# A decoder's last sums moved to TensorE, with identity products in TensorE's gaps

## The chip, the cores and the metric

The kernel runs on one core of one Trainium2 chip. The metric is the device time of the launch in microseconds (us), the median of three runs. All arithmetic is in float32 but for a few small operands. A profile of one further execution gives the instructions of each engine and, as the "granted clock", at which of its two levels TensorE ran: 1.00 is 2.4 GHz, 0.50 is 1.2 GHz.

## What is computed

A decoder of two layers on x [32, 64, 128] (2048 tokens of 128 features) and a context of the same shape. Each step is `x = layernorm(x + step(x))`:

1. self attention with 8 pairs of heads (a softmax minus lambda times a second one, a norm per head, a projection);
2. cross attention with 16 heads against the context;
3. first experts: 8 experts of 128x128 with SiLU, the two best by a softmax gate, mixed and projected;
4. an attention of 16 heads of 64 over the other axis (32 positions attend to each other, for each of 64 places);
5. a linear step from x and from the sum of the context;
6. last experts: norm with gamma and beta, a router with temperature 1.5, the two best of 8 experts (128 to 512, SiLU, 512 to 128), then

```python
        out = jnp.einsum('bte,betd->btd', wdense, y)
        return out + res
```

so that a token's last result is layernorm(res + out + res'), which the kernel computes as the layernorm of `x_res + p0 * taken0 + p1 * taken1`, where taken0 and taken1 are the rows of the token's two experts, p0 and p1 its two weights, and x_res the residual.

## The kernel before, in words

Tokens are handled in NT = 16 tiles of 128. There are four blocks, one after the other, with a barrier of all engines between them; inside a block each engine runs its own hand-written program, and the engines meet at semaphores. `in_steps` and `pipelined` set the order: a list of parts with a lag each, and step i issues part(i + lag) of each in the listed order. Each engine, and each DMA queue (SP's, ACT's, POOL's), works strictly in its own order.

**Pair attentions** (`pair_attentions`, both layers, N = 32 tiles in 32 + 9 steps). The last steps, i from N = 32 on, are a drain: only parts with a negative lag are left. On TensorE these are, in this order, gate (lag -6, L277), back (-5, a 128x128 transpose, L271), project (-3, L257) and heads_t (-2, L264). What joins them is a ring: back -> ScalarE copies the transpose (L426, feature_major) -> ScalarE's Ln and Exp for the root of the next tile (L375, L377; the same in-order engine) -> GpSimd scales the next tile (L461) -> TensorE's next back. The score bank psum[:, 3] is free by then.

**First experts** (`first_experts`). TensorE begins with the folding products (L684: 32 products of 64 rows, 128x128, of weights of the next block), ScalarE copies them out (L693, 8 copies of 128x512), and ScalarE's program then goes to the exponent of the gate (L501) and, after a table load, to the SiLU of the experts (L595). TensorE's next work is experts(0) (L561, L562). VectorE needs the exponent for the gate's weights, and mixes each tile with 8 operations. In the drain, the last four tiles, TensorE has mixed_t (L571), combine (L577) and back (a transpose, L582), each behind VectorE's and GpSimd's norm of a tile. The rest is `pipelined` with back at lag -3.

**Sequence attention, linear step and routing** (`sequence_linear`). It begins with forms (L775, blocks of four products, each copied out by ScalarE or VectorE), for the first tile four blocks and for the second one before the first scores (L783, L791). It ends with the scatter of tokens by expert, an indirect DMA by GpSimd (L1084).

**Last experts** (`last_experts`; it shares the block with the step before). SLOTS = 39 slots of 128 tokens, each with one expert's weights: transpose (L1191), 4 products to the hidden layer (L1198), SiLU (L1236), 4 products back (L1210), a copy (L1292), and an indirect DMA of the rows to DRAM (`results`, L1321). TensorE runs 26 products of the identity with itself (IDLE_PRODUCTS, L1184) while it waits for the routing. After the last slot:

- SP waits until all rows are in DRAM and issues 8 DMAs of 256 KB (L1178), two for each group of GROUP = 4 tiles, into `taken`.
- VectorE, for each group: 4 times `part_sum = taken0 * p0 + x_res` (L1303), 4 times `y = taken1 * p1 + part_sum` (L1307), 4 times bn_stats (L1311), 4 times bn_aggr (L1314).
- GpSimd, for each group: 4 small operations for 1/sqrt(variance + eps) and the shift (L1327 to L1333).
- ScalarE: y * rstd + shift for each of the 4 tiles (L1242) into `yout`.
- `outputs` (L1145): one DMA of 64 KB for each tile, even tiles on SP's queue, odd ones on ACT's. Its two sides are

```python
engine.dma_start(out_dram[:, 4 * t:4 * t + 4, :].rearrange("s p d -> p s d"), yout[:, t, :])
```

so that the destination's slowest dimension is 4 (p), then 32 (s) rows of 512 bytes, and the source has 128 partitions.

## Time and profile before

| | us |
|---|---|
| three runs | 543.64, 546.8, 543.63 |
| their median | 543.64 |
| the profiled execution's own time | 544.87 |
| its span, first to last instruction | 543.1 |
| busy: PE / DVE / ACT / POOL | 478.7 / 371.1 / 279.1 / 210.4 |
| mean granted clock of TensorE | 0.936 |

The profile numbers each instruction by the line of the kernel. PE is TensorE's matmuls, PEld its weight loads, DVE VectorE, ACT ScalarE, POOL GpSimd, SP the engine that issues DMAs. A float32 product of TensorE stands as two records, a float32 transpose as one; "x8" in a row of L1198 is thus four products. "[0.81 <-POOL ...]" is idle time of the engine before the instruction and who ended it. The time of a launch lies about 1.8 us above the span of the profile (544.87 against 543.1), and the median of the runs 1.23 us below the profiled execution's time.

### The profile page before, as it was taken

What the parts mean: (1) busy time and instruction counts of PE and PEld (TensorE: products, weight loads), DVE (VectorE), ACT (ScalarE), POOL (GpSimd) and SP (SyncE); (2) the same over time, 40 slices, a digit from 0 to 9 for tenths busy, and PEclk for the clock granted to TensorE, in tenths of its full rate; (3) what the DMA queues carried; (4) which work ended last, traced back from release to release, by engine and by line L of the source; (5) the groups of instructions that cost most, each with busy time, mean ns of one, the idle gap of its engine ahead of it and who ended that gap; (6) DMA issues with size and microseconds to landing.
All of it is one profiled execution on the core that took longest, in us unless ns stands there. A gap on an engine that the chain in (4) does not pass through costs nothing.

```text
span 543.1 us, 16833 instructions
## 1 busy us (share of the span) xinstructions
PE 478.7 (88%) x5774; PEld 381.3 (70%) x5774; DVE 371.1 (68%) x1155; ACT 279.1 (51%) x699; POOL 210.4 (39%) x317
## 2 busy tenths in 40 slices
PE   4999999999968999949999999999996789999900
PEld 2777778788756444437887887887774689999900
DVE  3788888787744888854667888888896724444354
ACT  2899999888845444423434544553543223333213
POOL 3356666655321222222111343244233514455523
PEclk9999999999976999968999999999999689999955
DMA  6564556100000000000000000000000177777352
GB/s 186 171 174 120 198 216 241 61 4 4 4 2 1 1 1 0 0 1 1 2 1 1 12 12 21 11 12 21 10 13 19 47 199 209 209 204 211 97 165 77
DMA packets 26798, 39.87 MB, mean 73 GB/s; under 512 B 3568, under 2 KB 17520, under 8 KB 26720
## 3 DMA queue, kind: packets, MB, share of 16 engines
q1 hardware_dynamic: 17776, 23.42, 13.2%
q10 hardware_dynamic: 6672, 10.75, 7.6%
q0 software_dynamic: 2272, 4.67, 2.5%
q8 instruction: 48, 0.79, 0.7%
q14 instruction: 30, 0.25, 0.1%
HBM read 24.12 MB, written 14.70 MB: 71 GB/s over the span
## 4 chain that ended last, share of the span: by engine, by line
PE 45%; DVE 4%; DMA 3%; issue 1%; POOL 1%; ACT 1%; SPq 0%; POOLq 0%; ACTq 0%; DVEq 0%
PE bank L775 11%; PE bank L835 11%; PE bank L1210 7%; PE bank L1198 6%; PE bank L803 3%; PE bank L791 3%; PE bank L823 1%; DMA wide<-results 1%; PE bank L1191 1%; DMA ffn_xs<-sorted 1%; PE bank L819 1%; DVE wide L1303 1%; DVE wide L1307 1%; DVE ffn_stats L1311 0%; PE bank L828 0%
## 5 line engine op out<-in xcount | busy, mean ns | idle before, releaser
L775 PE MATMUL bank<-seq_xg,fold_form 128*128 128x128 f32 x512 | 70.8, 286 | 1.4 <-POOL seq_xg L1057 1.2
L775 PEld LDWEIGHTS bank<-seq_xg,fold_form 128*128 128x128 f32 x512 | 65.2, 201 | 5.9 <-issue 4.4
L835 PE MATMUL bank<-fold_mix,wide 128*128 128x128 f32 x512 | 60.8, 277 | 0.0
L835 PEld LDWEIGHTS bank<-fold_mix,wide 128*128 128x128 f32 x512 | 58.4, 192 | 0.0
L1321 POOL DMA_INDIRECT results<-ffn_ys,ffn_target x39 | 37.3, 958 | 48.3 <-DVE ffn_ys L1292 47.1
L1236 ACT ACTIVATE ffn_hid<-bank 128x512 f32<-128x512 f32 x39 | 23.3, 598 | 60.8 <-PE bank L1198 60.8
L1198 PE MATMUL bank<-ffn_xst,fold_wt 128*128 128x128 f32 x312 | 42.3, 279 | 1.2 <-DVE ffn_xst L1284 1.2
L1210 PE MATMUL bank<-last_w,ffn_hid 128*128 x312 | 42.8, 281 | 0.0
L1077 POOL TENSOR_TENSOR res_b<-seq_normed,seq_context 128x128 f32<-128x128 f32 x16 | 7.2, 452 | 88.7 <-DVE seq_normed L925 88.7
L302 DVE TENSOR_REDUCE pair_top<-bank 128x16 f32<-128x1024 f32 x32 | 38.5, 1202 | 3.5 <-PE bank L196 3.2
L308 DVE TENSOR_TENSOR pair_score<-bank,pair_top 128x1024 f32<-128x1024 f32 x32 | 39.2, 1224 | 1.1
L1198 PEld LDWEIGHTS bank<-ffn_xst,fold_wt 128*128 128x128 f32 x312 | 38.8, 195 | 1.5 <-issue 1.5
L1210 PEld LDWEIGHTS bank<-last_w,ffn_hid 128*128 128x128 f32 x312 | 38.6, 195 | 1.0 <-issue 0.2
L1084 POOL DMA_INDIRECT sorted<-rows,seq_slot x32 | 31.8, 995 | 18.2 <-issue 17.9
L1284 DVE TENSOR_SCALAR ffn_xst<-bank,late 128x128 f32<-128x128 f32 x39 | 16.0, 410 | 33.5 <-PE bank L1191 33.5
L362 ACT ACTIVATE pair_probt<-bank 128x512 f32<-128x512 f32 x64 | 34.8, 594 | 7.3 <-PE bank L209 7.3
L438 POOL TENSOR_TENSOR pair_km<-pair_qk,early 128x512 f32<-128x512 f32 x32 | 33.3, 1042 | 12.5 <-ACT pair_qk L387 12.5
L248 PEld LDWEIGHTS bank<-pair_va,pair_probt 64*64 64x64 f32 x2048 | 32.8, 134 | 6.3 <-issue 6.3
L248 PE MATMUL bank<-pair_va,pair_probt 64*64 64x17 f32 (+1 forms) x2048 | 35.8, 205 | 0.8 <-ACT pair_probt L362 0.8
L562 PE MATMUL bank<-late,moe_xs 128*128 128x512 f32 x64 | 36.0, 645 | 0.0
L407 ACT ACTIVATE pair_prob<-pair_score 128x1024 f32<-128x1024 f32 x32 | 34.0, 1063 | 1.0 <-DVE pair_score L308 1.0
L209 PE MATMUL bank<-early,pair_prob 128*128 128x128 f32 x256 | 33.6, 273 | 0.6 <-ACT pair_prob L407 0.3
(222 smaller groups left out, 1048.5 us busy)
## 6 DMA issues: line engine op xcount, KB each, us to landing
fold_wt<-in_w ACTq DMA_DIRECT2D x39, 256.0 KB, 3.5
sorted<-rows SPq DMA_DIRECT2D x9, 975.0 KB, 4.1
ffn_xs<-sorted SPq DMA_DIRECT2D x39, 65.0 KB, 3.2
last_w<-in_w SPq DMA_DIRECT2D x8, 256.0 KB, 3.0
wide<-results SPq DMA_DIRECT2D x8, 256.0 KB, 4.8
late<-in_late SPq DMA_DIRECT2D x3, 575.5 KB, 5.2
late<-in_late SPq DMA_DIRECT2D x3, 575.0 KB, 4.5
xt_a<-in_xt SPq DMA_DIRECT2D x4, 256.0 KB, 5.2
```

Source lines behind the costliest of these rows:

```text
L209: last = nc.tensor.transpose(ps_t[half][:, P * j:P * j + P], prob[:, g:g + 2, :].rearrange("p g k -> p (g k)"), c["ident"])
L248: last = nc.tensor.matmul(ps_o[n][cols, g % 2, g // 2, :], probt[rows, g // 2, cols], va[n][rows, t % 2, u, g, :], start=True, stop=True)
L302: nc.vector.reduce_max(top[:].rearrange("p (r j) -> p r j", r=R), ps_s.rearrange("p r (j k) -> p r j k", k=S), axis=AX.X).then_inc(top_rea ...
L308: nc.vector.tensor_tensor(score[:].rearrange("p (r j) k -> p r j k", r=R), ps_s.rearrange("p r (j k) -> p r j k", k=S), top[:].rearrange(" ...
L362: nc.scalar.activation(probt[:, 4 * half:4 * half + 4, :], ps_t[half].rearrange("p (j q) -> p j q", j=4), ACT.Copy).then_inc((probt0_ready ...
L407: nc.scalar.activation(prob[:], score[:], ACT.Exp).then_inc(prob_ready, 1)
L562: nc.tensor.matmul(ps_e[2 * p + h][:], xs[:, p], w["expert"][:, cols], start=False, stop=True).then_inc(expert_done, 1)
L775: last = nc.tensor.matmul(ps_a[n % 2][:, P * j:P * (j + 1)], w["form"][:, 4 * n + j, :], xg[:, t % 2], start=True, stop=True)
L835: last = nc.tensor.matmul(ps_y, u[:, t % 2, h, :], w["mix"][:, h, :], start=h == 0, stop=h == H1 - 1)
L1198: last = nc.tensor.matmul(ps_h[t % 2][:, P * f:P * f + P], w1[:, t % RW, P * f:P * f + P], xst[:, t % 2], start=True, stop=True)
L1210: last = nc.tensor.matmul(ps_z[t % 2][:, 0:P], hid[:, t % 2, f, :], w["w2"][:, bass.ds(e, 1), f, :].rearrange("p e d -> p (e d)"), start=f ...
L1321: nc.gpsimd.indirect_dma_start(results, bass.IndirectOffsetOnAxis(target[:, t:t + 1], axis=0), ys[:, t % RY], None).then_inc(ys_sent[t % R ...
```

## The change

It has three parts.

1. In `pair_attentions`, gate(t) is followed on TensorE by products of the identity with itself: 2 for tile N - 6 and 4 for each of the last five tiles, 22 in all. They come ahead of the same step's back. They write the bank of the scores, and a wait for the last attention's copies stands ahead of them.
2. In `first_experts`, back(t) of the last four tiles is followed by 7, 4, 9 and 4 such products, 24 in all, into the first bank of the experts.
3. In `last_experts`, the end is rebuilt. VectorE makes 16 diagonal matrices diag(p1) in its slots 2 to 17. TensorE, after the last slot, puts x_res into four PSUM banks (4 products of 128x512 with the identity), runs 18 more identity products (IDLE_AT_END), and then for each group, as its rows arrive, adds diag(p1) * taken1 with 4 products. VectorE adds only taken0 * p0 to the bank (4 operations a group in place of 8). The root is taken by ScalarE (Ln and Exp, with a table load ahead) in place of GpSimd, the shift by VectorE; VectorE normalises the last tile of each group and the last but one of all, ScalarE the others. The 8 loads of `taken` are split: the first half of each group on SP's queue, the second on ACT's. Outputs 0 to 11, 12 and 14 go by SP's queue, 13 and 15 by ACT's.

```diff
@@ -276,6 +276,10 @@
                     till(pe, score_ready, t + 7)
                     nc.tensor.matmul(ps_g[:, NE * (t - NT):NE * (t - NT + 1)], layers[1]["xt_next"][:, tile(t)], layers[1]["gate"],
                                      start=True, stop=True).then_inc(gate_done, 1)
+                if t >= N - 6:
+                    pe.wait_ge(probt1_ready, N)
+                    for _ in range(2 if t == N - 6 else 4):
+                        nc.tensor.matmul(psum[:, 3, 0:P], c["ident"], c["ident"], start=True, stop=True)
             in_steps(N, (-6, gate), (1, scores), (-5, back), (0, transposes(0)), (0, transposes(1)), (3, queries_keys), (1, values),
                      (0, weighted), (-3, project), (-2, heads_t))
@@ -580,6 +584,9 @@
                 pe.wait_ge(norm.normed, t + 1)
                 ge(pe, xp_ready, t)
                 nc.tensor.transpose(ps_b[:, 0:P], norm.out[:], c["ident"]).then_inc(back_done, 1)
+                if isinstance(t, int) and t >= NT - 4:
+                    for _ in range((7, 4, 9, 4)[t - NT + 4]):
+                        nc.tensor.matmul(ps_e[0][:, 0:P], c["ident"], c["ident"], start=True, stop=True)
             pipelined(pe, [(0, mixed_t), (-1, combine), (-3, back), (2, experts)])
...
-        part_sum, y = wide[1][:, 0], wide[1][:, 1]
...
+        diag, y = wide[1][:, 0], wide[1][:, 1]
+        stats, mv, logs, rstd = sb("stats", [P, NT, 6]), sb("mv", [P, NT, 2]), sb("logs", [P, 4]), sb("rstd", [P, NT])
+        shift = sb("shift", [P, NT])
...
+        GROUP, IDLE_PRODUCTS, IDLE_AT_END = 4, 26, 18
...
+        ps_y = [banks[n] for n in (4, 5, 0, 1)]
...
+        def results_in(engine, half):
+            for p in range(RY):
+                engine.wait_ge(ys_sent[p], nth(SLOTS - 1 - (SLOTS - 1 - p) % RY, RY))
+            for g in range(NT // GROUP):
+                tiles_of = slice(GROUP * g + 2 * half, GROUP * g + 2 * half + 2)
+                src = results[SLOTS_SPARE * P:, :].rearrange("(t p k) d -> p t (k d)", k=2, p=P)[:, tiles_of, :]
+                engine.dma_start(taken[:, tiles_of].rearrange("p t k d -> p t (k d)"), src).then_inc(taken_in[g], 16)
+        def by_vector(t):
+            return t % GROUP == GROUP - 1 or t == NT - 2
+        by_scalar = [t for t in range(NT) if not by_vector(t)]
+        by_dve = [t for t in range(NT) if by_vector(t)]
         def outputs(engine, tiles):
             for t in tiles:
-                engine.wait_ge(normed, t + 1)
+                if by_vector(t):
+                    engine.wait_ge(normed_last, by_dve.index(t) + 1)
+                else:
+                    engine.wait_ge(normed, by_scalar.index(t) + 1)
                 engine.dma_start(out_dram[:, 4 * t:4 * t + 4, :].rearrange("s p d -> p s d"), yout[:, t, :]).then_inc(out_sent, 16)
...
-            for p in range(RY):
-                sp.wait_ge(ys_sent[p], nth(SLOTS - 1 - (SLOTS - 1 - p) % RY, RY))
-            for g in range(NT // GROUP):
-                for half in range(2):
-                    tiles_of = slice(GROUP * g + 2 * half, GROUP * g + 2 * half + 2)
-                    src = results[SLOTS_SPARE * P:, :].rearrange("(t p k) d -> p t (k d)", k=2, p=P)[:, tiles_of, :]
-                    sp.dma_start(taken[:, tiles_of].rearrange("p t k d -> p t (k d)"), src).then_inc(taken_in[g], 16)
-            outputs(sp, range(0, NT, 2))
+            results_in(sp, 0)
+            outputs(sp, [*range(NT - GROUP), NT - 4, NT - 2])
             sp.wait_ge(out_sent, 16 * NT)
...
+            pe.wait_ge(xst_ready, SLOTS)
+            for g in range(NT // GROUP):
+                nc.tensor.matmul(ps_y[g][:], c["ident"], x_res[:, GROUP * g:GROUP * (g + 1), :].rearrange("p t d -> p (t d)"), start=True, stop=False)
+            for _ in range(IDLE_AT_END):
+                nc.tensor.matmul(ps_h[0][:, 0:P], c["ident"], c["ident"], start=True, stop=True)
+            pe.wait_ge(diag_ready, NT)
+            for g in range(NT // GROUP):
+                pe.wait_ge(taken_in[g], 32)
+                for n in range(GROUP):
+                    t = GROUP * g + n
+                    last = nc.tensor.matmul(ps_y[g][:, P * n:P * n + P], diag[:, t, :], taken[:, t, 1, :], start=False, stop=n == GROUP - 1)
+                last.then_inc(part_done, 1)
...
+            nc.scalar.preload_act_table_set("natural_log_exp_and_others")
+            results_in(act, 1)
             for g in range(NT // GROUP):
-                act.wait_ge(rstd_ready, 4 * (g + 1))
-                for t in range(GROUP * g, GROUP * (g + 1)):
-                    nc.scalar.activation(yout[:, t, :], y[:, t, :], ACT.Identity, bias=shift[:, 1, t:t + 1],
-                                         scale=rstd[:, 1, t:t + 1]).then_inc(normed, 1)
-                outputs(act, range(GROUP * g + 1, GROUP * (g + 1), 2))
+                tiles_of = slice(GROUP * g, GROUP * (g + 1))
+                act.wait_ge(sum_step, 3 * GROUP * (g + 1))
+                till(act, root_step, 2 * g)
+                nc.scalar.activation(logs[:], mv[:, tiles_of, 1], ACT.Ln, bias=c["eps"][:, 0:1]).then_inc(root_step, 1)
+                act.wait_ge(root_step, 2 * g + 1)
+                nc.scalar.activation(rstd[:, tiles_of], logs[:], ACT.Exp, scale=-0.5).then_inc(root_step, 1)
+                act.wait_ge(shift_ready, g + 1)
+                for t in [t for t in range(GROUP * g, GROUP * (g + 1)) if not by_vector(t)]:
+                    nc.scalar.activation(yout[:, t, :], y[:, t, :], ACT.Identity, bias=shift[:, t:t + 1],
+                                         scale=rstd[:, t:t + 1]).then_inc(normed, 1)
+            outputs(act, [NT - 3, NT - 1])
...
-            in_steps(SLOTS, (2, feature_major), (0, output))
+            def diagonal(t):
+                if t == 0:
+                    dve.wait_ge(step, PLACES + 3)
+                nc.vector.tensor_scalar(diag[:, t, :], c["ident"], prob[:, 1, t:t + 1], None, ALU.mult).then_inc(diag_ready, 1)
+            in_steps(SLOTS, (2, feature_major), (0, output), (-2, diagonal, NT))
+            def shifts(g):
+                tiles_of = slice(GROUP * g, GROUP * (g + 1))
+                dve.wait_ge(root_step, 2 * g + 2)
+                nc.vector.scalar_tensor_tensor(shift[:, tiles_of], mv[:, tiles_of, 0], -1.0, rstd[:, tiles_of], ALU.mult, ALU.mult
+                                               ).then_inc(shift_ready, 1)
+            def norms(g):
+                for t in [t for t in range(GROUP * g, GROUP * (g + 1)) if by_vector(t)]:
+                    nc.vector.tensor_scalar(yout[:, t, :], y[:, t, :], mv[:, t, 0:1], rstd[:, t:t + 1], ALU.subtract, ALU.mult).then_inc(normed_last, 1)
             for g in range(NT // GROUP):
                 group = range(GROUP * g, GROUP * (g + 1))
-                done = 4 * GROUP * g
+                done = 3 * GROUP * g
                 dve.wait_ge(taken_in[g], 32)
-                if g == 0:
-                    dve.wait_ge(step, PLACES + 3)
-                for t in group:
-                    nc.vector.scalar_tensor_tensor(part_sum[:, t, :], taken[:, t, 0, :], prob[:, 0, t:t + 1], x_res[:, t, :],
+                dve.wait_ge(part_done, g + 1)
+                for n, t in enumerate(group):
+                    nc.vector.scalar_tensor_tensor(y[:, t, :], taken[:, t, 0, :], prob[:, 0, t:t + 1], ps_y[g][:, P * n:P * n + P],
                                                    ALU.mult, ALU.add).then_inc(sum_step, 1)
+                if g:
+                    shifts(g - 1)
+                    norms(g - 1)
                 for n, t in enumerate(group):
                     dve.wait_ge(sum_step, done + n + 1)
-                    nc.vector.scalar_tensor_tensor(y[:, t, :], taken[:, t, 1, :], prob[:, 1, t:t + 1], part_sum[:, t, :],
-                                                   ALU.mult, ALU.add).then_inc(sum_step, 1)
+                    nc.vector.bn_stats(stats[:, t, :], y[:, t, :]).then_inc(sum_step, 1)
                 for n, t in enumerate(group):
                     dve.wait_ge(sum_step, done + GROUP + n + 1)
-                    nc.vector.bn_stats(stats[:, t, :], y[:, t, :]).then_inc(sum_step, 1)
-                for n, t in enumerate(group):
-                    dve.wait_ge(sum_step, done + 2 * GROUP + n + 1)
                     nc.vector.bn_aggr(mv[:, t, :], stats[:, t, :]).then_inc(sum_step, 1)
+            shifts(NT // GROUP - 1)
+            norms(NT // GROUP - 1)
...
-            for g in range(1, NT // GROUP + 1):
-                tiles_of = slice(GROUP * (g - 1), GROUP * g)
-                pool.wait_ge(sum_step, 4 * GROUP * g)
-                nc.gpsimd.tensor_tensor(rstd[:, 0, tiles_of], mv[:, tiles_of, 1], c["eps"][:, 0:GROUP], ALU.add).then_inc(rstd_ready, 1)
-                nc.gpsimd.tensor_tensor(shift[:, 0, tiles_of], mv[:, tiles_of, 0], c["minus"][:, 0:GROUP], ALU.mult).then_inc(rstd_ready, 1)
-                pool.wait_ge(rstd_ready, 4 * g - 3)
-                nc.gpsimd.tensor_tensor(rstd[:, 1, tiles_of], rstd[:, 0, tiles_of], c["neghalf"][:, 0:GROUP],
-                                        ALU.pow).then_inc(rstd_ready, 1)
-                pool.wait_ge(rstd_ready, 4 * g - 1)
-                nc.gpsimd.tensor_tensor(shift[:, 1, tiles_of], shift[:, 0, tiles_of], rstd[:, 1, tiles_of], ALU.mult).then_inc(rstd_ready, 1)
```

## Rows read from the trace of the kernel before

**Rows 1.** Windows of the core: busy us of PE, PEld, DVE, ACT, POOL, clock, DMA, GB/s.

```profile
155.60:166.50 10.90, 6.30 (x23) 5.00 (x23) 2.77 (x12) 4.05 (x16) 3.19 (x5) 0.50 0.00 0
166.50:172.60 6.10, 6.10 (x56) 6.10 (x58) 3.63 (x50) 2.78 (x6) 0.50 (x2) 0.50 0.01 3
...
234.10:241.70 7.60, 1.93 (x5) 0.97 (x5) 3.02 (x11) 1.53 (x5) 2.26 (x7) 0.50 0.00 1
241.70:247.70 6.00, 5.96 (x28) 5.96 (x29) 2.79 (x3) 2.01 (x3) 0.42 (x1) 0.50 0.01 1
...
439.00:442.30 3.30, 3.30 (x16) 3.30 (x17) 0.54 (x2) 0.60 (x1) 0.00 (x0) 0.50 0.66 151
442.40:517.30 74.90, 72.70 (x639) 71.51 (x637) 30.71 (x111) 22.14 (x37) 37.34 (x39) 1.00 0.67 181
```

**Rows 2.** Timeline of the pair attentions' drain: start, us, engine, line, operation, [idle before].

```profile
151.22 0.30 PE L271 MATMUL bank<-early,res_a 128*128 128x128 f32 x1 [0.38 <-issue]
...
162.19 0.47 PE L271 MATMUL bank<-early,res_a 128*128 128x128 f32 x1 [0.81 <-POOL res_a L461]
162.70 0.28 ACT L426 ACTIVATE xt_a<-bank 128x128 f32<-128x128 f32 x1 [1.55 <-PE bank L271]
...
163.59 0.79 POOL L461 TENSOR_SCALAR res_a<-pair_y,pair_moments,pair_roots 128x128 f32<-128x128 f32 x1 [1.46 <-ACT pair_roots L377]
...
164.44 0.48 PE L271 MATMUL bank<-early,res_a 128*128 128x128 f32 x1 [0.81 <-POOL res_a L461]
```

**Rows 3.** The same timeline, start of the first experts' block.

```profile
166.50 3.78 PE L684 MATMUL bank<-late,fold_wt 64*128 64x128 f32 x32 [0.62 <-PEq L141]
...
168.58 1.08 ACT L693 ACTIVATE fold_mix<-bank 128x512 f32<-128x512 f32 x2 [2.39 <-PE bank L684]
...
173.19 0.39 PE L561 MATMUL bank<-eb,ones 3*128 3x512 bf16 x1
...
174.25 0.31 ACT L501 ACTIVATE moe_route_ex<-moe_route_ex 128x128 f32<-128x128 f32 x1
```

**Rows 4.** Timeline of TensorE in the first experts' drain and after.

```profile
232.32 0.71 PE L571 MATMUL bank<-early,moe_mixed 128*128 128x128 f32 x4 [2.10 <-DVE moe_mixed L626]
...
233.36 0.27 PE L582 MATMUL bank<-early,moe_normed 128*128 128x128 f32 x1
...
235.42 0.77 PE L577 MATMUL bank<-late,moe_mixt 128*128 128x128 f32 x2 [1.79 <-DVE moe_y L94]
...
237.29 0.47 PE L582 MATMUL bank<-early,moe_normed 128*128 128x128 f32 x1 [0.89 <-DVE moe_normed L115]
...
240.02 0.47 PE L582 MATMUL bank<-early,moe_normed 128*128 128x128 f32 x1 [2.25 <-DVE moe_normed L115]
...
241.74 7.58 PE L775 MATMUL bank<-seq_xg,fold_form 128*128 128x128 f32 x40 [1.25 <-POOL seq_xg L1057]
```

**Rows 5.** The costliest groups of the page, TensorE's products of 128x512.

```profile
L562 PE MATMUL bank<-late,moe_xs 128*128 128x512 f32 x64 | 36.0, 645 | 0.0
```

**Rows 6.** Timeline of the end, from the last slot's products to the last result.

```profile
512.94 2.16 PE L1210 MATMUL bank<-last_w,ffn_hid 128*128 x16
...
522.18 1.14 DVE L1303 SCALAR_TENSOR_TENSOR wide<-wide,ffn_prob,res_a 128x128 f32<-128x128 f32 x4 [6.75 <-DMA wide<-results]
...
524.28 0.87 DVE L1311 BATCH_NORM_STATS2 ffn_stats<-wide 128x6 f32<-128x128 f32 x4
525.06 0.36 DVE L1314 BATCH_NORM_AGGREGATE ffn_mv<-ffn_stats 128x2 f32<-128x6 f32 x4
...
527.40 1.26 ACT L1242 ACTIVATE res_b<-wide,ffn_shift,ffn_rstd 128x128 f32<-128x128 f32 x3 [13.66 <-POOL ffn_shift L1333]
...
538.03 0.48 ACT L1242 ACTIVATE res_b<-wide,ffn_shift,ffn_rstd 128x128 f32<-128x128 f32 x1
```

**Rows 7.** DMA of 529 to 543 us: GB/s in 40 slices, and packets.

```profile
GB/s 10 63 83 64 82 80 83 88 85 88 32 64 83 56 82 86 85 88 86 88 83 88 63 83 88 88 85 85 88 88 86 83 88 88 86 83 88 78 0 0
DMA packets 2112, 1.05 MB, mean 75 GB/s; under 512 B 64, under 2 KB 2112, under 8 KB 2112
```

More of the change, by code:

```diff
@@ L1119, in last_experts @@
         taken = wide[0][:].rearrange("p a h d -> p (a h) d").rearrange("p (t k) d -> p t k d", k=2)
-        part_sum, y = wide[1][:, 0], wide[1][:, 1]
-        stats, mv, rstd = sb("stats", [P, NT, 6]), sb("mv", [P, NT, 2]), sb("rstd", [P, 2, NT])
-        shift = sb("shift", [P, 2, NT])
-        GROUP, IDLE_PRODUCTS = 4, 26
+        diag, y = wide[1][:, 0], wide[1][:, 1]
+        stats, mv, logs, rstd = sb("stats", [P, NT, 6]), sb("mv", [P, NT, 2]), sb("logs", [P, 4]), sb("rstd", [P, NT])
+        shift = sb("shift", [P, NT])
+        GROUP, IDLE_PRODUCTS, IDLE_AT_END = 4, 26, 18
         step, exped = sem("step"), sem("exped")
@@ L1131, in last_experts @@
         out_done, ys_ready, target_ready = sem("out_done"), sem("ys_ready"), sem("target_ready")
-        sum_step, rstd_ready, normed, out_sent = sem("sum_step"), sem("rstd_ready"), sem("normed"), sem("out_sent")
+        sum_step, root_step, shift_ready, out_sent = sem("sum_step"), sem("root_step"), sem("shift_ready"), sem("out_sent")
+        diag_ready, part_done, normed, normed_last = sem("diag_ready"), sem("part_done"), sem("normed"), sem("normed_last")
         ps_x, ps_h, ps_z = banks[0:2], banks[2:4], banks[6:8]
+        ps_y = [banks[n] for n in (4, 5, 0, 1)]
         EX, MANY, TILES, LOW, GAP, END, PAST, OWNERF, OVER, OWNER, OVERF, AREA, PLACE, PLACES = range(1, 15)
```

## The prediction

> **What bounds the kernel now.** I read the windows first, cut where the granted clock changes [rows 1], then the timeline of each cut [rows 2 to 4, 6], then the DMA view of the end [rows 7]. TensorE is busy for 478.7 of 543.1 us, so most of the span moves with it; the change touches the places where it isn't. The windows show these: from 155.6 to 172.6 us and from 234.1 to 247.7 us TensorE has the lower clock (0.50), in the first part of each because it has little to do (6.30 of 10.9 us, 1.93 of 7.6 us), in the second although it has nothing but work (6.10 of 6.10, 5.96 of 6.00). These two second parts are what identity products can win: there TensorE pays double because of what it did before. After 517.3 us it does nothing.
>
> One identity product is two records. At the higher clock 639 records took 72.70 us, 0.114 each, so 0.23 us a product; at the lower, 28 in 5.96, 0.213 each, so 0.43 us [rows 1].
>
> **Pair drain (22 products).** The ring of a step is back, ScalarE's copy, Ln and Exp, GpSimd's scaling, and back again: 162.19 to 164.44, 2.25 us, with TensorE idle for 0.81 us in front of each back [rows 2]. At the lower clock ScalarE's copy begins 0.51 us after back begins (162.19 to 162.70); a back at the higher clock lasts 0.30 in place of 0.47 [rows 2]. I take 0.16 a step for five steps: 0.8 us gained if the clock stays up. The products of a step (4 x 0.23 = 0.9 us) then fit: the 0.81 us of idle time, less the 0.16 by which the ring is shorter, plus some 0.3 us by which gate and its like are shorter at the higher clock, is 0.95. So they cost nothing, by a hair. If that cover is gone, that is, at the lower clock, they take 1.7 us, 0.9 more than the idle time, and everything of the next step waits behind them on TensorE's queue. The added wait for the last copies of the attentions costs nothing: TensorE's weighted(31) ahead of it has waited for the same.
>
> Will the clock stay up? It fell at 155.6; the first two products come at about 155.1, just ahead of that. The drain's own work, 6.30 us at the lower clock, would be some 3.4 of 10.1 us at the higher one; with 22 x 0.23 = 5.1 us of products it is 8.5 of 10.1 [rows 1]. The rows show the clock down where TensorE is mostly idle and up where it is full, and not what lies between; 8.5 of 10.1 is nearer to full. I take it that it holds, with a doubt.
>
> **Folding products and the first experts.** They last from 166.50 to 173.19, 6.7 us, all at the lower clock, and at the higher one 3.35 us. Behind them two things wait. TensorE's experts(0) would begin 3.3 us earlier. ScalarE's 8 copies go in pairs of 1.08 us; eight need 4 x 1.0 = 4.0 us and begin 2.08 us after the products, at the higher clock 1.2 [rows 3]. So ScalarE ends them and starts the gate's exponent at 1.2 + 4.0 = 5.2 us after the block's start in place of 7.75 (174.25 - 166.50): 2.55 us gained. VectorE's gate weights, the table load and the first SiLU all hang on that exponent, so of the 3.3 us the smaller number counts; what is late next is ScalarE's copies. I take 2.6.
>
> **Drain of the first experts (24 products).** Of TensorE's four last backs, at 233.36, 235.98, 237.29 and 240.02, the products fill the gaps behind: 7 x 0.23 = 1.6 us against 1.79 idle before combine (235.42), 4 = 0.9 against 0.89, 9 = 2.1 against 2.25, 4 = 0.9 against 1.25 before the next block's first product at 241.74 [rows 4]. At the higher clock nothing is late (bound: 0 to 0.2 us); that drain is VectorE's and GpSimd's, and it gains only the shorter last backs, 0.2 us. The next block's first 40 records take 7.58 us up to the first scores (0.19 each) [rows 4]; at 0.114 they take 4.6, and ScalarE's and VectorE's copies of 0.6 to 0.7 us for each 0.9 us block keep up. I take 2.8, bounds 0 (clock not held) and 3.0. One weak place is there: TensorE is idle for 2.10 us up to 232.32 [rows 4], and the products come only after it. If the clock falls there, the 7 products alone last 3.0 us, but then TensorE is solidly busy, as from 241.7 to 247.7, after which the clock came back. So a fall would partly mend itself.
>
> **The end.** *TensorE*: its last slot ends at 515.1 (512.94 + 2.16) [rows 6]; then 4 products of 128x512: by size 4 x 4 x 0.23 = 3.6, by the group of L562 (two records, 0.645 us each at most) 5.2 [rows 5]; nearest by operation and type is the size, I take 3.7. Then 18 x 0.23 = 4.1, up to 522.9. Then a group's 4 products, 0.9, and 0.2 to VectorE: it begins at 524.0. *Before* it began at 522.18 [rows 6]. So the products, not the loads, set the start, and what splitting the loads over two queues wins (0 to 2 us of issue) nobody waits for. *VectorE*: a group took 2.10 (eight sums, 522.18 to 524.28) + 0.78 + some 0.3 = 3.1 to 3.2 us [rows 6]; now 1.1 (read from PSUM; 0.26 to 0.33 an operation) + 0.78 + 0.28 and 0.4 for the shift and one tile, about 2.55. The first result is done after 524.0 + 2.16 + 1.1 (the next group's sums come first) + 0.15 + 0.5 = 527.9; before, 527.40 + 0.48 = 527.88. Level. The last result is done at about 535.3 in place of 538.51: 3.2 us earlier. The diagonals, 16 x 0.3 us, lie in slots where VectorE is busy 30.71 of 74.90 us [rows 1] and cost nothing.
>
> But is the last result what ends the run? From 530 to 542.3 us the DMA moves 82 to 88 GB/s almost without a break, and goes on for 3.8 us after the last result (538.51) [rows 7]. 16 x 64 KB at 87 GB/s is 12.0 us. The packets are 2112 for 16 transfers of 128 rows: 64 over, so 4 closing ones for each, which says that each transfer runs on 4 engines. I read this as a queue of writes at 0.75 us a tile that began at 529.2 and is full from then on but for holes (the slices of 32, 56 and 63 GB/s) of 1.1 us in all (13.1 against 12.0). The change leaves these transfers as they are. The first one starts as before, so only the holes can go: 0.9 us gained, of the 3.2 that the engines gain; bounds 0 and 3.2.
>
> The Trainium skill ("DMA: Bandwidth & Descriptors", section "Why a DMA increments its semaphore by 16 and not by 1") says that such a transfer is spread over the largest number up to 16 that divides the slowest dimension of both sides. Here these are 4 and 128, so 4 engines, the same ones for both queues; the trace agrees, with its 4 closing packets a transfer. It speaks against this part of the change: by it no work of VectorE or ScalarE ends the run sooner. Without it one would add 3.2 us for the end, not 0.9.
>
> **Sum.** 0.8 + 2.6 + 0.2 + 2.8 + 0.9 = 7.3 us. The profiled execution's 544.87 becomes 537.6 (span 543.1 to 535.8); the median of the runs stands 1.23 lower, so 543.64 - 7.3 = 536.3. Later the clock is low once more while TensorE is full, 3.30 us from 439.0 [rows 1]; with all that lies ahead moved, such a stretch may go or double, worth 1.7 us either way.
>
> **Rivals.**
>
> *A, one of the two clocks isn't held.* For it: the first pair of products comes only 0.5 us before the fall, and the idle stretch ahead of 232.32 stays. Against: the products fill nearly every other gap. It loses 3.4 us (pair drain) or 3.0 (first experts): 539.5. Chance 0.21.
>
> *B, slower.* The clock stays low in both drains and the products make their own gaps. Place: TensorE's queue ahead of back. Price at 0.43 us: 5 steps x (1.7 - 0.81) = 4.5 us; in the second drain 24 x 0.43 = 10.3 us against some 6.2 idle, 4.1 us. It decides from the point where a step's products last longer than the 0.81 us in front of back, which at the lower clock they do twice over. 543.64 + 8.6 - 0.9 = 551.3. Against: once products fill the gaps TensorE is busy throughout, and after such stretches the clock came back three times (172.6, 247.7, 442.3) [rows 1]. Chance 0.08.
>
> *C, the end isn't bound by its writes*, and the 3.2 us count whole: 534.0. For it: only that the closing packets prove no order in time. Against: 3.8 us of full flow after the last result. Chance 0.09.
>
> *D, the products do nothing*, since the clock falls anyway but they delay nothing: only the end gains, 542.7. Chance 0.09.
>
> My forecast has 0.53. Below 538.2 (faster by over 1%, about what a measurement of this kernel can tell from no change) lie nearly all of the forecast, C and a little of A: 0.62. Within 1%: 0.30. Slower: 0.08. The range reaches to C's end and over A: 533.8 to 541.0.
>
> **What would show it.** In the changed profile: granted clock 1.00 from 155.6 to the end of the folding products, which last 3.3 to 3.5 us; 40 records of forms in about 4.6 us; VectorE's first sum at 523 to 525 (shifted), its groups 2.5 us apart; outputs flowing at 82 to 88 GB/s for 12 us with no break, 3 or more us past the last result. Wrong if backs in a drain come over 2.3 us apart, or if the flow of the outputs has gaps at its end.

## The result, and the profile after

Over 22 runs each, the changed kernel takes 541.88 us in the median (536.88 to 546.04) and the kernel before 544.85 (541.38 to 547.68). The ratio is 0.9925, with a 95% interval from 0.9905 to 0.9945: 0.75% faster, 4.1 us (3.0 to 5.2). It leaves out two runs of the changed kernel that count as slow (545.41 and 546.04); the medians of all runs lie 3.0 us apart, at the edge of the interval. The forecast of 536.3 us, 7.3 us less, is outside this, and 541.88 is above its range. The kernel before scatters by 6.3 us from run to run and the changed one by 9.2, where the three runs known ahead lay within 3.2; a single pair of profiles is thus weak, and what follows goes by stages.

The profiled execution of the changed kernel has a span of 540.5 us (before 543.1) and a mean clock of 0.970 (before 0.936). The windows of its two drains and what follows them, with the columns of [rows 1]:

```profile
155.30:168.00 12.70, 11.61 (x72) 10.00 (x73) 3.52 (x14) 4.22 (x17) 3.31 (x6) 0.87 0.00 1
168.00:171.80 3.80, 3.78 (x65) 3.68 (x65) 3.64 (x50) 2.62 (x6) 0.51 (x2) 1.00 0.00 0
...
231.20:241.10 9.90, 8.93 (x60) 8.38 (x60) 3.93 (x15) 2.26 (x6) 2.67 (x8) 0.83 0.01 3
241.10:246.00 4.90, 4.86 (x41) 4.79 (x42) 2.78 (x3) 2.56 (x4) 0.41 (x1) 1.00 0.00 0
```

The drains (first and third row) are still partly at the lower clock (0.87 and 0.83), but the folding products and the forms are not. In [rows 1] both were: the folding products took from 166.5 to 173.2, now 3.8 us, and the forms 7.4 us, now 4.8.

TensorE in the pair attentions' drain (L282 are the added products, L271 the back; compare [rows 2]):

```profile
157.40 2.06 PE L282 MATMUL bank<-early 128*128 128x128 f32 x8
...
164.48 1.14 PE L282 MATMUL bank<-early 128*128 128x128 f32 x8
165.64 0.33 PE L271 MATMUL bank<-early,res_a 128*128 128x128 f32 x1
...
166.58 1.14 PE L282 MATMUL bank<-early 128*128 128x128 f32 x8
168.02 2.06 PE L691 MATMUL bank<-late,fold_wt 64*128 64x128 f32 x32 [0.30 <-PEq L141]
...
171.79 0.38 PE L565 MATMUL bank<-eb,ones 3*128 3x512 bf16 x1
```

The group of four that meets the lower clock takes 2.06 us, the others 1.14. The clock fell at 156.7 and was back at 160.1: one stretch of 3.4 us, where [rows 1] has 17 us. No idle time stands ahead of back any more. The last group (166.58) ends at 167.72, and only then do the folding products start. ScalarE at the same place:

```profile
166.76 0.28 ACT L435 ACTIVATE logits<-bank 128x128 f32<-128x128 f32 x1 [0.48 <-PE bank L277]
...
173.01 0.38 ACT L505 ACTIVATE moe_route_ex<-moe_route_ex 128x128 f32<-128x128 f32 x1
```

Its last copy of the drain ended at 167.04; the exponent of the gate begins 5.0 us after the folding products, 7.75 in [rows 3].

The end of the first experts (L589 are the added products, L613 ScalarE's copy of the last back; what ended a wait is in brackets):

```profile
239.26 1.06 PE L589 MATMUL bank<-early 128*128 128x128 f32 x8
239.47 0.39 ACT L613 ACTIVATE xt_b<-bank 128x128 f32<-128x128 f32 x1 [2.11 <-PE bank L586]
240.58 1.28 ACT L997 ACT_TABLE_LOAD   x1 [0.72 <-PEq L532]
```

ScalarE has finished its copy at 239.86 and waits for TensorE's queue, which is busy with the last four products until 240.32.

The end (L1242 the 18 products, L1248 diag(p1) * taken1, L1361 VectorE's sums, L1285 ScalarE's results; compare [rows 6]), then the DMA of the last 16 us in 40 slices (compare [rows 7]):

```profile
516.18 4.18 PE L1242 MATMUL bank<-early 128*128 128x128 f32 x36
...
520.67 1.13 PE L1248 MATMUL bank<-wide 128*128 128x128 f32 x8 [0.31 <-DMA wide<-results]
521.91 1.12 DVE L1361 SCALAR_TENSOR_TENSOR wide<-wide,ffn_prob,bank 128x128 f32<-128x128 f32 x4 [8.68 <-PE bank L1248]
...
524.01 1.09 DVE L1361 SCALAR_TENSOR_TENSOR wide<-wide,ffn_prob,bank 128x128 f32<-128x128 f32 x4
...
525.21 1.26 ACT L1285 ACTIVATE res_b<-wide,ffn_shift,ffn_rstd 128x128 f32<-128x128 f32 x3 [0.55 <-DVE ffn_shift L1348]
...
532.09 0.88 ACT L1285 ACTIVATE res_b<-wide,ffn_shift,ffn_rstd 128x128 f32<-128x128 f32 x2 [0.23 <-DVE ffn_shift L1348]
```

```profile
GB/s 0 0 0 0 0 52 84 81 87 86 87 76 83 83 87 74 87 87 86 78 86 87 87 86 87 87 86 86 86 87 87 86 87 87 87 83 22 0 0 0
DMA packets 2112, 1.05 MB, mean 66 GB/s; under 512 B 64, under 2 KB 2112, under 8 KB 2112
```

The first sum begins 9.0 us after the last slot's products (512.90), against 7.1; 8.9 was forecast. But the 18 products end at 520.36, and TensorE then waits 0.31 us for the rows of the first group: the loads set this start, and not the products. The groups stand 2.1 to 2.4 us apart. The first result is done 12.8 us after the last slot in both kernels, the last one after 20.1 us in place of 23.4. The flow of results has lost its large holes, still runs at up to 88 GB/s, and ends 6.7 us after the last result: the end as a whole takes 27.6 us where it took 28.0.

### The profile page after: what moved, and what is told of

Same layout as the page of the kernel before. It is cut to its first block, busy times and chain, and to the rows that moved or that the text cites. A ratio compares the mean times of both kernels' runs of the same rounds, so it can differ in the third digit from the quotient of the medians.

```text
span 540.5 us, 17175 instructions
## 1 busy us (share of the span) xinstructions
PE 496.8 (92%) x5942; PEld 396.7 (73%) x5942; DVE 371.9 (69%) x1164; ACT 279.8 (52%) x703; POOL 203.1 (38%) x301
## 3 DMA queue, kind: packets, MB, share of 16 engines
q1 hardware_dynamic: 17480, 22.76, 12.8%
## 4 chain that ended last, share of the span: by engine, by line
PE 45%; DVE 4%; DMA 2%; issue 1%; ACT 1%; POOL 1%; SPq 0%; POOLq 0%; ACTq 0%; DVEq 0%
PE bank L842 11%; PE bank L782 11%; PE bank L1232 7%; PE bank L1220 6%; PE bank L810 3%; PE bank L798 3%; PE bank L830 1%; PE bank L1213 1%; DVE wide L1361 1%; PE bank L826 1%; DMA wide<-results 1%; DMA ffn_xs<-sorted 1%; DVE ffn_stats L1368 1%; DMA sorted<-rows,seq_slot 0%; PE bank L835 0%
## 5 line engine op out<-in xcount | busy, mean ns | idle before, releaser
L782 PE MATMUL bank<-seq_xg,fold_form 128*128 128x128 f32 x512 | 68.2, 278 | 1.0 <-POOL seq_xg L1064 0.8
L782 PEld LDWEIGHTS bank<-seq_xg,fold_form 128*128 128x128 f32 x512 | 62.6, 193 | 5.5 <-issue 4.4
L842 PE MATMUL bank<-fold_mix,wide 128*128 128x128 f32 x512 | 62.4, 281 | 0.1
L842 PEld LDWEIGHTS bank<-fold_mix,wide 128*128 128x128 f32 x512 | 60.0, 196 | 0.1
L1028 ACT ACTIVATE seq_xt<-bank 128x128 f32<-128x128 f32 x16 | 4.4, 277 | 58.4 <-PE bank L826 58.4
```

Of the source, the lines that this page charges most:

```text
L782: last = nc.tensor.matmul(ps_a[n % 2][:, P * j:P * (j + 1)], w["form"][:, 4 * n + j, :], xg[:, t % 2], start=True, stop=True)
L842: last = nc.tensor.matmul(ps_y, u[:, t % 2, h, :], w["mix"][:, h, :], start=h == 0, stop=h == H1 - 1)
```

## The experiments

All ratios are to the kernel before. As the clock falls at other places in each run, I read each profile by stages. This table, worked out from the starts and ends in each profile, is what most verdicts rest on (us). The first stage goes from the end of the last weighted sums to the start of the folding products; the next ones from start to start, the context being the first product after the forms (L783 of the kernel before); "last slot" is the end of the last slot's products, "last result" the end of the last normalised tile, and the last column goes on to the end of the span. Where the clock is said to fall, a stretch at the lower clock begins.

| | last weighted sums to folding products | these to the exponent | last mix (L571) to forms | forms to context | last slot to first sum | first sum to last result | to the end |
|---|---|---|---|---|---|---|---|
| before | 12.07 | 7.75 | 9.42 | 7.42 | 7.07 | 16.34 | 4.54 |
| after | 12.78 | 5.00 | 10.02 | 4.80 | 9.01 | 11.05 | 7.53 |
| e1 | 11.97 | 5.00 | 9.43 | 7.42 | 7.05 | 16.00 | 4.64 |
| e2 | 12.10 | 7.72 | 9.76 | 4.81 | 7.44 | 16.00 | 4.60 |
| e3 | 12.10 | 6.60 | 9.44 | 6.79 | 9.32 | 11.05 | 7.55 |
| e4 | 12.96 | 4.99 | 9.82 | 4.81 | 9.10 | 13.23 | 2.85 |
| e5 | 12.07 | 6.63 | 9.43 | 6.81 | 7.09 | 15.99 | 4.43 |
| e6 | 11.95 | 4.99 | 9.75 | 4.81 | 8.94 | 11.34 | 7.39 |
| e7 | 11.94 | 5.00 | 9.75 | 4.81 | 9.31 | 11.05 | 7.27 |
| e8 | 11.96 | 5.00 | 9.75 | 4.80 | 8.91 | 11.05 | 2.93 |
| e9 | 11.28 | 5.00 | 9.28 | 4.81 | 9.23 | 11.04 | 7.34 |
| e10 | 11.29 | 4.99 | 9.27 | 6.36 | 8.96 | 11.05 | 2.91 |
| e11 | 12.07 | 6.51 | 9.43 | 6.76 | 7.02 | 15.99 | 4.73 |
| e12 | 11.29 | 6.57 | 9.28 | 6.20 | 10.08 | 11.05 | 2.91 |

What isn't in the table is nearly the same for all. From the exponent to the last mix every profile has 58.1 us. From the context to the last slot it is 264.0 to 268.8 us, 267.1 in the mean of the nine profiles with the rebuilt end and its 16 diagonals and 267.0 in that of the five without: the diagonals cost nothing that shows, and most of the scatter from profile to profile lies here.

**e1, the 22 products of the pair drain alone** (the first hunk of the diff on the kernel before).

> The kernel before with the 22 products of the pair attentions' drain alone. Theory (the clock still falls for one stretch inside the drain and comes back within it, because the products keep TensorE busy; while it is low they delay the backs by 0.7 us, and the folding products then run at the higher clock, 2.8 us gained up to the exponent): 2 us faster, ratio 0.996. Rival 1 (the prediction's terms, clock held throughout): 3.4 us faster, 0.994. Rival 2 (the products gain nothing, what was gained came from elsewhere): 0 to 1 us slower. In its profile the backs of the drain stand 2.1 us apart where the clock is 1.00 and about 2.9 where it is 0.50.

Ratio 0.9979 (0.995 to 1.0009): the theory's 0.996 and no change both fit; the prediction's 0.994 is out. In this profile the clock never fell in the drain, where the theory expected a fall; and yet the drain took 11.97 us against 12.07, a gain of 0.1 us where 0.8 had been forecast. Its timeline shows why:

```profile
163.97 0.33 PE L271 MATMUL bank<-early,res_a 128*128 128x128 f32 x1
...
164.91 1.14 PE L282 MATMUL bank<-early 128*128 128x128 f32 x8
165.09 0.28 ACT L435 ACTIVATE logits<-bank 128x128 f32<-128x128 f32 x1 [0.48 <-PE bank L277]
...
166.34 0.90 PE L688 MATMUL bank<-late,fold_wt 64*128 64x128 f32 x11 [0.30 <-PEq L141]
```

From the second on the backs stand 2.1 us apart (2.25 before). From the last weighted sums to the end of ScalarE's last copy (165.37) it is 11.0 us, before 11.8: the 0.8 us came. But TensorE's last four products end only at 166.05, 0.68 us later, and the folding products start 0.3 us after these, behind the barrier. So these four give all but 0.1 us back.

**e2, the 24 products of the first experts' drain alone** (the second hunk).

> The kernel before with the 24 products of the first experts' drain alone. Theory (one low stretch begins near the idle time ahead of the products; the first 7 at 0.43 us each put combine and what follows 0.6 us later, the next block's 40 records of forms run at the higher clock, 2.6 us less): 2 us faster, ratio 0.996. Rival 1 (clock held): 3.0 us faster, 0.9945. Rival 2 (it gains nothing): same time.

Ratio 0.9944 (0.9916 to 0.9972), with the theory's 0.996 inside it, and rival 1's 0.9945 too; rival 2 is out. In the profile the clock fell in the drain for one stretch (233.5 to 236.9), as the theory has it; the forms gain 2.6 us and the drain loses 0.3, where the theory had 0.6. The same profile has the pair drain without products, and there the clock stayed low from 155.0 to 172.0.

**e3, the rebuilt end alone** (both hunks out of the changed kernel).

> The changed kernel without its 22 and 24 products in the drains: the rebuilt end alone. Theory (the end is bound by the writes of the results, which begin as late as before and need 12 us): 0.4 us faster, ratio 0.999. Rival (the end counts for what VectorE and ScalarE win, 3.3 us): 0.994. In the profile the time from the end of the last slot's products to the end of the span is 27.6 us, where it was 28.0.

Ratio 0.9988 (0.9954 to 1.0022), the rival's 0.994 is out. Last slot to the end: 9.32 + 11.05 + 7.55 = 27.9 us, of 28.0 before; the theory's 27.6 isn't reached. Over all profiles with the old transfers this end takes 27.7 us in the mean with the rebuilt end (after, e3, e6, e7, e9) and 27.9 without it (before, e1, e2, e11): the rebuilt end gains 0.2 us.

**e4, the changed kernel's results by other transfers.** The number and the size of the transfers stay.

```diff
-                engine.dma_start(out_dram[:, 4 * t:4 * t + 4, :].rearrange("s p d -> p s d"), yout[:, t, :]).then_inc(out_sent, 16)
+                for p in places:
+                    engine.dma_start(out_dram.rearrange("s (t p) d -> p s t d", p=4)[p][:, tiles_of, :],
+                                     yout[B * p:B * (p + 1), tiles_of, :]).then_inc(out_sent, 16)
```

> The changed kernel with the same results written by other transfers: for each group of four tiles 4 transfers of 64 KB, one for each place p of the token's four, so that the slowest dimension of both sides is 32 and not 4 (two on SP's queue, two on ACT's; each waits for the whole group). Theory (the writes at 4 engines bind the end): more closing packets, about 16 a transfer, a flow well above 87 GB/s, the end 3.5 to 4 us earlier, so about 8 us faster than the kernel before, ratio 0.986. Rival (the flow of 87 GB/s is set by something else, the size of the packets of 512 bytes or the memory): no more than the changed kernel gains, 0.9925, or less since each transfer waits for a whole group.

Ratio 0.9914 (0.9881 to 0.9947), short of 0.986; the rival's 0.9925 is inside, and only the trace decides. The DMA of its last 21 us, in 40 slices (the first eleven or twelve are the loads of `taken`):

```profile
GB/s 127 281 380 377 388 365 341 361 351 349 318 152 10 0 0 0 0 14 210 259 18 0 0 61 252 187 0 0 0 97 269 134 0 0 95 266 139 0 0 0
```

The writes now come in bursts of up to 269 GB/s with nothing between them, and the last result is followed by 2.85 us, not 7.5. The rows written are still of 512 bytes, so the 87 GB/s were a matter of how the transfers are laid out, not of the rows' size. But 2.2 us were lost again: first sum to last result went from 11.05 to 13.23; ScalarE now issued transfers ahead of each next Ln, and e8 takes them off it.

**e8, as e4, with the transfers of the first three groups all on SP's queue.**

```diff
-            outputs(sp, (0, 1))
+            outputs(sp, range(NT // GROUP - 1), range(4))
+            outputs(sp, [NT // GROUP - 1], (0, 1))
...
+            outputs(act, [NT // GROUP - 1], (2, 3))
```

> The changed kernel with the results written as in e4_after_outputs_by_place, by place and group, but all transfers of the first three groups on SP's queue and only two of the last group on ACT's. Theory (in e4 ScalarE's own transfers stood ahead of its Ln and Exp, which stretched the time from the first to the last result from 7.26 to 9.44 us; the writes themselves were off the path): first to last result 7.3 us again, last result to the end of the span 2.9 us, so from the last slot to the end 23.0 us where the changed kernel has 27.6, ratio 0.984. Rival (something else stretched e4's end): as e4, 25.2 us, 0.988.

Ratio 0.9878 (0.9834 to 0.9921): the theory's 0.984 and the rival's 0.988 are both inside. The stages are as the theory has them: 11.05 and 2.93, last slot to the end 22.9 us. The results now have 256 closing packets for 16 transfers, 16 each, where [rows 7] has 4 each. With e3 this settles the end: the engines win 3.3 us there, and the writes on 4 engines took them.

**e5, the same layout of the results in the kernel before.**

> The kernel before with nothing changed but its result transfers, by place and group (places 0 and 1 on SP's queue, 2 and 3 on ACT's). Theory (behind the last result of the kernel before, at 538.51, there are 4.5 us of writes that are a queue on 4 engines): last result to the end of the span 2.9 us in place of 4.5, so 1.6 us faster, ratio 0.997; by so much the kernel before was already bound by its writes. Rival (the kernel before isn't bound by them, only the changed one is): 4.5 us stay, same time.

Ratio 1.0013 (0.9984 to 1.0042): the theory fell. 4.43 us stayed behind the last result. The data had landed 2.3 us before the span's end, but the trace has a closing DRAIN on GpSimd there, at its last small operation, and the barrier follows it. SyncE's own DRAIN comes when all results are written (start in the span, duration in ns):

```
e5      SyncE  DRAIN            540.88     7
e5      GpSimd DRAIN            536.32  6120
e5      GpSimd EVENT_SEMAPHORE  542.48    17
before  SyncE  DRAIN            542.84    13
before  GpSimd DRAIN            536.60  6120
before  GpSimd EVENT_SEMAPHORE  542.87    17
```

In e5 SyncE is ready at 540.88 and GpSimd, 536.32 + 6.12, at 542.44. So the kernel before had two things ending within 0.2 us of each other, the writes (542.84) and GpSimd's drain (542.72). In the changed kernel GpSimd's last work is the scatter at 514, and its drain is over at 521.0; the layout of e8 pays there and not here, as the change takes the roots off GpSimd.

**e7, 3 and 8 more products in the idle time ahead of the drains' first products.**

> The changed kernel with 3 more identity products behind the last transposes of the pair attentions, in TensorE's 0.79 us of waiting ahead of the last weighted sums, and 8 more behind the fifth last back of the first experts, in the 2.1 us of waiting that come ahead of the other products. Theory (in both drains the clock falls because of an idle time ahead of the first products): no low stretch in either drain, each drain 0.6 us shorter than in the changed kernel, ratio 0.990. Rival (the clock falls for one stretch all the same, or wherever the small products of the weighted sums stand): as the changed kernel, 0.9925.

Ratio 0.9911 (0.9879 to 0.9943), with the theory's 0.990 and the rival's 0.9925 both inside. No fall in either drain. But e6 and e8, without the edit, have none either, and the same lengths to 0.05 us (11.95 and 9.75). So with the clock held the pair drain takes 11.95 us, with a fall 12.8 to 13.0; the second 9.75 against 9.76 to 10.0; whether the 11 products make a fall rarer is open.

**e9, without the last four products of each drain** (`if N - 6 <= t < N - 1:` and `(7, 4, 9, 0)`).

> The changed kernel without the last 4 products of each drain, which stand behind the last gate and the last back with nothing of the block behind them but the barrier of all engines. Theory (the barrier waits for them: in e1, with the clock at 1.00 all through the drain, they ended at 166.05, 0.68 us after ScalarE's last copy): the folding products begin 0.6 us earlier after the last weighted sums, the forms 0.4 us earlier after the drain, 1 us in all, unless the idle time makes the clock fall; ratio 0.9905. Rival (the barrier has another late engine, or the clock falls in the gap): no gain, or up to 3 us lost where it falls.

Ratio 0.9908 (0.9881 to 0.9935). The pair drain takes 11.28 in place of 11.95 us, the second 9.28 in place of 9.75: 0.67 + 0.47 = 1.1 us, as the theory says. The ratio's own gain is inside the scatter, so only the stages speak against the rival's "no gain".

**e6, the changed kernel without the 18 products ahead of the results; e12, e10 without them.**

> The changed kernel without the 18 identity products ahead of the results. Theory (they, and not the arrival of the rows, set when VectorE's first sum begins, 9.0 us after the last slot's products; a group's product then costs 0.43 us in place of 0.23, and the rows of the first group land some 7.8 us after the last slot): first sum at 8.6 to 9.6 us, so 0.4 us earlier to 0.6 later, and the same time to within 0.5 us of the changed kernel, ratio 0.9925. Rival (the products are needed to keep the sums fast): over 1 us later than the changed kernel.

> e10_combined without the 18 identity products ahead of the results. Theory (in the profile of e6 the first sum began 8.9 us after the last slot without them, and 8.9 to 9.3 with them, so the arrival of the rows sets it and the products do nothing): the same as e10 to within 0.2%. Rival (e6's worse median, 0.9964 against 0.9925, was theirs): 0.3 to 0.4% slower than e10.

e6: 0.9964 (0.9936 to 0.9992); the theory's 0.9925 is out, and the rival's "over 1 us later" fits the ratio, but not the profile, in which the end takes 27.7 us (27.6 in the changed kernel). The first sum comes after 8.94 us, in the range of the theory but against its reason, for without the products the start is the same:

```profile
520.11 1.13 PE L1248 MATMUL bank<-wide 128*128 128x128 f32 x8 [4.26 <-DMA wide<-results]
```

The rows are there 7.7 us after the last slot. In the seven profiles with the products these are done before the rows come, at 7.7 to 8.1 us, and TensorE waits 0.2 to 0.6 us for them.

e12: 0.9889 (0.9857 to 0.992) against e10's 0.9842 (0.9793 to 0.989); its first sum comes after 10.08 us, since TensorE had the lower clock:

```profile
521.64 6.51 PE L1253 MATMUL bank<-wide 128*128 128x128 f32 x32 [4.49 <-DMA wide<-results]
```

These are the 16 products of diag(p1), from 521.64 on; the first group of them had the lower clock, and the first sum comes 1.1 us later than in e10 (0.2 of it because the rows did). In e6's profile the clock fell at 521.3, as the first sum began. In the seven profiles with the 18 products it fell at least 2 us after the last of these 16 products. So "they do nothing" is wrong: they guard against a loss of about 1 us that some runs would have. Both ratios are worse without them by 0.4 to 0.5%, over 2 us, more than this stage shows; how much of that is real remains open, as the intervals overlap.

**e10, e7, e8 and e9 together.**

> The changed kernel with the edits of e7 (3 and 8 more products in the idle time ahead), e8 (results by place and group, on SP's queue) and e9 (no products in front of the barriers) together. Theory (they touch different stages and add up; against the changed kernel 4.5 us at the end, 1 us at the barriers, some 0.5 us on average for the falls of the clock in the drains): 534.5 us in the median, ratio 0.981. In the profile: last weighted sums to folding products 11.3 us, last mix to forms 9.3, last slot to the end of the span 23.0. Rival (without products in front of the barriers the clock falls there more often): no better than e8, 0.988.

536.27 us, ratio 0.9842 (0.9793 to 0.989): 1.6% faster than the kernel before, and outside the changed kernel's interval. Over six runs the theory's 0.981 and the rival's 0.988 are both inside. The stages of the theory came (11.29, 9.27, 22.9 us from the last slot). But so did the rival's fall: in this profile the clock fell at 239.3, 0.2 us after the forms began, and these took 6.36 us and not 4.8; in e12 it fell 1.2 us after they began (6.20), and also 0.1 us after the folding products began (6.57). e9, without products at the barriers either, has neither fall.

**e11, the kernel before once more.**

> The kernel before itself, unchanged, for one more profile. Theory (where the clock falls and comes back is not fixed to the program, so that a stage at the lower clock has another length from run to run): the low stretches begin at other times than 155.6, 234.1, 421.8 and 438.9 by up to 3 us, or are longer or shorter by whole stretches of 3.4 us, and the stages without a change of clock keep their length to within 0.1 us. Rival (the clock follows the program alone): the same times to within 0.2 us.

The low stretches begin at 156.9, 232.0, 409.5, 423.2 and 440.2, and the first two last 13.7 us each, where the first profile had 17.1 and 13.7. Both drains and the start of the first sum agree to 0.1 us, but the two stages that were to gain don't: 6.51 to the exponent (7.75), 6.76 for the forms (7.42). The theory holds for these. It fails at the end: first sum to last result takes 15.99 us against 16.34, with TensorE idle, and e1, e2 and e5 have 16.0 too, so here the first profile was the odd one.

## Why the prediction was wrong

The sign was right, and so was the main mechanism, that the products buy back the clock behind both drains; the forecast said 7.3 us, and 4.1 (3.0 to 5.2) came. The step that failed is that the drains' products cost nothing; besides, the gains behind the drains were sized from one profile. By its own steps:

- **Pair drain, 0.8 us gained: failed.** Measured: 0.1 gained when the clock holds (e1, e6, e7, e8: 11.94 to 11.97 against 12.07), 0.7 to 0.9 lost when it falls (after, e4). The spacing of the backs came out right (2.1 us), and without the last four products the 0.8 us are there (e9, 11.28). What failed is "they cost nothing": five groups were counted as having a next back to wait for, but the fifth stands in front of the barrier and has no cover. It costs 0.67 us (e9).
- **Drain of the first experts, 0.2 gained: failed for the same reason.** 0.33 lost when the clock holds, 0.33 to 0.6 when not (e2, e4, after), of which the last four products are 0.47 (e9). The prediction compared them with the 1.25 us up to the next block's first product, although the barrier's work lies in those 1.25 us and begins only when TensorE is done.
- **The clock holds.** In the nine kernels with products in the pair drain it fell there in two (after, e4), and in e12 0.1 us after the folding products began. In the nine with products in the other drain it fell there in three (after, e2, e4), and in e10 and e12 just behind. The forecast had "it holds, with a doubt", and rival A a loss of 3.4 us for a fall. A fall costs 0.8 to 1.0 us there and 0 to 0.3 in the second drain: all five falls in drains with products lasted 3.4 us, where the drains without them had 13.7 to 17.1. That mending was argued for the second drain, and A priced it at nothing.
- **Folding products and exponent, 2.6: right for the profile, too large for the median.** 2.75 against the profile shown before. But in the five profiles with the folding products mostly at the lower clock the stage lasts 7.75, 7.72, 6.60, 6.63 and 6.51 us, 7.04 in the mean: 2.0 gained. The forms likewise: 2.6 against the one profile (forecast 2.8), 2.2 against the mean of the five without the products (7.42, 7.42, 6.79, 6.81, 6.76: 7.04).
- **The end, 0.9: bound by its writes, as forecast; 0.2 to 0.4 in size.** First result, last result and the flow at 87 GB/s came as worked out. The first sum's 8.9 us came by luck: "the products, not the loads, set the start" is wrong, since TensorE waits for the rows, and without the 18 products the start is the same (e6). Nor did the split loads bring their rows earlier: the first group was there 4.2 us after its issue, 3.5 before; why is open, as no run splits the loads alone. Of the 1.1 us of holes 0.4 went (12.65 us of flow in place of 13.07, the first write 14.1 us after the last slot in both). And the long flow was that of one profile: e1, e2 and e11, with the old end, have 12.6 to 12.7 us.

With the means and the pair's 0.4 the sum is 0.1 - 0.3 + 2.0 + 2.2 + 0.4 = 4.4 us with the clock held in the drains, and 3.2 with falls in both (- 0.8 - 0.6 + 2.0 + 2.2 + 0.4): around the measured 4.1. Of the 3.2 us by which the forecast was too large, the drains are 1.2 to 2.4, the one profile taken for all runs 1.2, the end 0.5. Rivals B, C and D fell: no drain grew by more than 0.9 us, the writes bound the end (e3, e8), and the products won time (e2). Rival A's fall came in some profiles, at less than a third of its price.

The Trainium skill's rule on how a transfer is spread ("DMA: Bandwidth & Descriptors", "Why a DMA increments its semaphore by 16 and not by 1") gives 16 engines for a slowest dimension of 32 on both sides, in place of 4. The trace agrees: the same 64 KB moved in bursts of up to 269 GB/s (e4) and not 88, with 16 closing packets each (e8) and not 4.

## What to carry to other kernels

Work put into an idle engine's gap is free only as long as something else of the same stage is still to come: behind the last wait before a barrier it delayed the next block, here by 0.67 and 0.47 us for four products. Before counting what faster engines win at an end, look at whether the transfers still flow after the last result, and at how many engines each of them runs on. And where a stage's length hangs on the clock, take it from several profiles: one of them showed 17 us at the lower clock where another had 13.7. A stage that comes out at its forecast length can still have another cause: look at what ended the wait ahead of it.

## What was not expected of the hardware

- The clock's low stretches are not fixed to the program: the same kernel had them at 155.6 to 172.7 and at 156.9 to 170.6 us, and one at 409.5 to 416.4 that the first profile doesn't have. Both kernels' times scatter by 6 to 9 us.
- GpSimd's closing drain lasted 6.12 us at a last small operation, in the kernel before and in e5, and 7.20 us at its last indirect DMA in the changed kernel; the barrier of the program's end waited for it in e5.
- 16 transfers of 64 KB took 12 us with a destination of [4, 32, 512 bytes] and with [32, 4, 512 bytes] bursts of 1.2 us for each four (e4; 1.9 where all four stood on one queue, e8).
